# The term u times D of a Mamba block joins the state sum behind state 5 in place of behind the last state

### What does this kernel compute?

```python
# x: (16, 2048, 1024); d_inner 2048; 16 states; 2 sequences on each core
xi, z = split(x @ in_proj_w)
xi    = silu(conv4(xi))                       # u
dt    = softplus(x_dbl[..., :64] @ dt_proj_w + dt_proj_b)
def step(h, xs):
    u_t, dt_t, B_t, C_t = xs
    h = exp(dt_t * A) * h + (dt_t * u_t) * B_t
    return h, sum_n(h * C_t)                  # over 16 states
y = scan(step) + u * D                        # the term u * D
y = y * silu(z)
# then y @ out_proj_w, a sigmoid gate, a layer norm, a top-1 expert layer, a layer norm
```

### What does the change do?

The four products of u times D are issued behind the gather of state 4 (`SKIP = 4`; TensorE does that in the step of state 9) and no more behind that of state 15. The last gather product closes the sum, and its semaphore `s_ymm` is what `gate_y` and the load of u wait for; `s_ygrp` is gone.

```diff
+SKIP = 4
@@ load_u
-                wait(e, s_ygrp, g - 1)
+                wait(e, s_ymm, N * (g - 1))
@@ gather
                     mm = e.matmul(psY[:, hh:hh + 512], ident[:, :],
                                   prod[i % NPR][:, hh:hh + 512],
-                                  start=(n == 0), stop=False)
+                                  start=(n == 0), stop=(n == N - 1))
                 mm.then_inc(s_ymm, 1)
-                if n == N - 1:
+                if n == SKIP:
                     dc = g % NDC
                     for part in range(2):
                         for hh in (0, 512):
-                            mm = e.matmul(psY[:, hh:hh + 512],
+                            e.matmul(psY[:, hh:hh + 512],
                                      diagd[:, dc * 256 + part * 128: ...],
                                      u_sb[g % 2][:, hh:hh + 512],
-                                          start=False, stop=(part == 1))
-                    mm.then_inc(s_ygrp, 1)
+                                     start=False, stop=False)
@@ gate_y
-                e.wait_ge(s_ygrp, g + 1)
+                e.wait_ge(s_ymm, N * (g + 1))
```

More of the change, by code:

```diff
@@ L437, in build_nc @@
         s_ymm = sem("s_ymm")
-        s_ygrp = sem("s_ygrp")
         s_y = sem("s_y")
@@ L1032, in gather @@
                         for hh in (0, 512):
-                            mm = e.matmul(psY[:, hh:hh + 512],
-                                          diagd[:, dc * 256 + part * 128:
-                                                dc * 256 + part * 128 + 128],
-                                          u_sb[g % 2][:, hh:hh + 512],
-                                          start=False, stop=(part == 1))
-                    mm.then_inc(s_ygrp, 1)
+                            e.matmul(psY[:, hh:hh + 512],
+                                     diagd[:, dc * 256 + part * 128:
+                                           dc * 256 + part * 128 + 128],
+                                     u_sb[g % 2][:, hh:hh + 512],
+                                     start=False, stop=False)
             for hh in range(2):
```

### Where does the old version spend its time?

How to read it: one execution, slowest core, us unless ns; L and a number is a source line. 1 busy time by engine, 2 the same in 40 slices (tenths; PEclk the granted TensorE clock), 3 DMA queues, 4 the chain that set the end, 5 groups by cost and what they waited for, 6 DMA issues and landing times.

```text
span 3188.5 us, 56729 instructions; the slowest of 8 cores (3163.3 to 3188.5 us)
## 1 busy us (share of the span) xinstructions
PE 2524.3 (79%) x16928; PEld 1291.1 (40%) x16928; DVE 2880.9 (90%) x1858; ACT 2246.8 (70%) x2984; POOL 2483.0 (78%) x1203
## 2 busy tenths in 40 slices
PE   4757888887778788876888888777788888679998
PEld 1323444444334444443344444433344444334443
DVE  3878999999989999999999999999999999958845
ACT  3447888787778887877788878778667676535532
POOL 1337999999979999999899999898899999933200
PEclk9977999999779999998799999986899999889999
DMA  8923222123131221231222212313656643175641
GB/s 222 286 64 77 60 61 62 51 62 100 54 85 58 61 62 54 62 97 57 83 60 60 62 50 62 96 57 90 175 134 140 157 114 87 50 250 186 208 143 67
DMA packets 298981, 316.23 MB, mean 99 GB/s; under 512 B 119837, under 2 KB 224317, under 8 KB 298239
## 3 DMA queue, kind: packets, MB, share of 16 engines
q1 hardware_dynamic: 294528, 299.49, 33.0%
q0 software_dynamic: 4160, 13.12, 1.4%
HBM read 217.87 MB, written 94.67 MB: 98 GB/s over the span
## 4 chain that ended last, share of the span: by engine, by line
DVE 28%; issue 27%; PE 25%; ACT 9%; DMA 7%; POOL 1%; SPq 1%; DVEq 1%; ACTq 0%; POOLq 0%
DVE hb L1584 20%; PE psb L1009 6%; PE psY L1025 4%; ACT da L1345 3%; PE psG L970 3%; PE psG L924 3%; PE psP L1089 2%; DMA xst<-x_fm 2%; DMA wstage<-w_in 2%; DVE cacc L1500 2%; PE psY L1033 1%; PE psG L941 1%; PE psP L1099 1%; POOL prod L1815 1%; DMA uc<-u_hbm 1%
## 5 line engine op out<-in xcount | busy, mean ns | idle before, releaser
L1815 POOL TENSOR_TENSOR prod<-hb,warena 128x1024 bf16<-128x1024 bf16 x960 | 2064.6, 2179 | 193.4 <-DVE hb L1584 179.3
L1345 ACT ACTIVATE da<-dt,acol 128x1024 f32<-128x1024 f32 x1024 | 1169.7, 1150 | 487.1 <-DVE hb L1584 479.6
L1584 DVE TENSOR_TENSOR_SCAN hb<-da,hstate,psb 128x1024 bf16<-128x1024 f32 x512 | 1155.5, 2323 | 23.1 <-PE psb L1009 17.3
L1584 DVE TENSOR_TENSOR_SCAN hb<-da,psb 128x1024 bf16<-128x1024 f32 x512 | 1127.9, 2265 | 48.6 <-PE psb L1009 41.8
L1009 PE MATMUL psb<-warena,dut 128*128 128x128 bf16 x8192 | 681.3, 231 | 260.3 <-DVE hb L1584 249.2
L1009 PEld LDWEIGHTS psb<-warena,dut 128*128 128x128 bf16 x8192 | 545.2, 103 | 642.3 <-issue 581.1
L1025 PE MATMUL psY<-prod,ident 128*128 128x512 bf16 x2048 | 664.7, 409 | 29.9 <-DVE ybf L1556 26.9
L924 PE MATMUL psG<-xb,wsl 128*128 128x512 bf16 x1536 | 411.3, 392 | 54.6 <-ACT dt L1233 30.0
L924 PEld LDWEIGHTS psG<-xb,wsl 128*128 128x128 bf16 x1536 | 149.8, 100 | 261.6 <-issue 107.6
L941 PE MATMUL psG<-xip,csl 128*128 128x512 bf16 x768 | 206.0, 392 | 27.7 <-ACT dt L1233 13.6
L970 PE MATMUL psG<-xb,wsl 128*128 128x512 bf16 x768 | 191.4, 382 | 7.2 <-ACT dt L1233 3.8
(11 more groups left out here) (135 smaller groups left out, 2588.5 us busy)
## 6 DMA issues: line engine op xcount, KB each, us to landing
wsl<-w_hbm SPq DMA_DIRECT2D x96, 256.0 KB, 2.9
wsl<-y_hbm SPq DMA_DIRECT2D x96, 256.0 KB, 4.3
wstage<-w_in SPq DMA_DIRECT2D x16, 1024.0 KB, 13.9
usb<-u_hbm SPq DMA_DIRECT2D x64, 256.0 KB, 3.1
zsb<-z_hbm SPq DMA_DIRECT2D x64, 256.0 KB, 4.3
y_hbm<-ybf SPq DMA_DIRECT2D x64, 256.0 KB, 3.7
xf<-x_fm SPq DMA_DIRECT2D x16, 1024.0 KB, 10.0
Lt<-x_tm SPq DMA_DIRECT2D x32, 512.0 KB, 9.6
```

The source lines that it names most:

```text
L1345: e.activation(out=da[i % NDA][:, :], in_=dt32[g % 2][:, :], func=AF.Exp, scale=acol[:, dc * 16 + n:dc * 16 + n + 1]).then_inc(s_da, 1)
L1584: e.tensor_tensor_scan(hb[Q % 2][:, (n % GN) * SH:(n % GN + 1) * SH], da[i % NDA][:, :], psb[i % 2][:, :], hstate[:, col:col + 1] if sh el ...
L1815: e.tensor_tensor(prod[i % NPR][:, :], hb[(i // GN) % 2][:, n % GN * SH:(n % GN + 1) * SH], warena[:, 16384 + n * SH:16384 + (n + 1) * SH] ...
```

### What were the times without the change?

| | |
|---|---|
| profiled execution's own time | 3190.05 us |
| its span, slowest core | 3188.5 us |
| VectorE (DVE) busy | 2880.9 us, 90% |
| GpSimd (POOL) busy | 2483.0 us, 78% |
| TensorE (PE) busy | 2524.3 us, 79% |
| ScalarE (ACT) busy | 2246.8 us, 70% |
| granted clock of TensorE, mean | 0.916 |
| scans on VectorE (L1584), 1024 | 2283.4 us busy |
| `gate_y` on VectorE (L1556), 64 | 78.3 us busy, 1224 ns each |
| first gather behind a gate (L1025) idle for it | 26.9 us, 60 times |

### What happened to the run time?

New time over old: 0.9921, so faster.

The changed kernel took 3162.79 us (median of 22 runs, 3154.66 to 3217.81) against 3206.26 us for the kernel before, run again beside it (22 runs). The ratio is 0.9921 with a 95% interval of [0.9894, 0.9949]: 0.8% less time, clear of the noise. Executions of either kernel in which some cores are granted a lower clock take some 50 us longer; the ratio compares only those without it, while the two medians count all executions, and so their quotient (0.986) is lower than the ratio. The profiled execution took 3161.14 us (before: 3190.05 us) with a span of 3159.6 us on core 5 (before: 3188.5 us on core 1). States are counted from 0 here, so the products stand behind the gather of state 4, the fifth one, which the title calls state 5.

A forecast was written before the change was run, and what follows sets the result against it. VectorE was taken to set the pace in the scan stage, its waits for TensorE being winnable. 25 + 5 - 3 = 27 us off 3223.68 us gave 3197 us, put at 3193 us because of earlier runs, range 3150 to 3232 us.

The forecast's parts named there:

- The start of the argument: In the scan stage VectorE sets the pace (13 scans back to back in 28.41 us), so its waits for TensorE can be won.
- The term of 25 us less waiting at the gate: At the gate, 31.3 us of waits in 33 places: short ones go wholly, the longest (3.2 us) partly; gain 25 us.
- The term of 5 us less waiting for psb in the scans behind the gate: Scans' psb waits, 59.1 us, lose 5 us where the late step of state 4 had delayed the next drives.
- The term of 3 us lost in the fuller step of state 9: Products in the step of state 9 mostly fit at the full clock; low-clock blocks lack slack, costing 3 us.
- The slack: Step of state 9: TensorE through the transposes by 618.1 us, next drive at 618.99 us, leaving 0.9 us for the products.
- The danger named: Low clock delays drive 10 and du transposes up to 2 us, or throttling grows; psb waits outweigh the gain: some 3245 us.
- The sum: Whole kernel: 25 + 5 - 3 = 27 us, or 0.8%, off 3223.68 us, giving 3197 us.

### Why was the prediction right, and which of its terms were off?

**The main cause.** In the scan stage VectorE sets the pace. Once in each of the 64 blocks it needs the finished sum of 16 state products from TensorE, for the gate by silu(z), and before the change the four products of u times D (1.03 us from the first start to the last end, 0.86 us of TensorE's time) were done last ahead of it. TensorE came late to that point in about half of the blocks, those in which it had been granted a lower clock just before (figures in the last part): the gate's wait was 31.3 us in 33 places in the profiled execution and is 6.4 us in 6 with the change, 24.9 of the 28.9 us between the two executions. The time fell by 0.8% (ratio 0.9921 [0.9894, 0.9949]). With the products doubled in their old place the gate waited 58.6 us more on the mean over the cores, the profiled spans were 36.1 us longer, and the kernel took 1.9% more (1.2 to 2.7%): most of that wait goes into the time.

**The start of the argument: VectorE sets the pace, so its waits are what can be won.** Right. Leaving the products out altogether gives 0.9913 [0.9876, 0.9949], which can't be told from moving them: behind the gate TensorE's work costs next to nothing here (3.8 us of waits for psb), and its place is what counts. The Trainium skill, page "Perfetto Trace Analysis", section "Optimization Strategy", advises just this reading, to take the gaps of the most contended engine and ask what would end them sooner. The trace agrees: VectorE's gap at the gate shrank by 24.9 us and the profiled execution by 28.9 us, while TensorE's busy time hardly changed (2524.3 and 2513.4 us).

**The term of 25 us less waiting at the gate.** Right in mechanism and in size: 24.9 us between the profiled cores, 23.8 us on the mean of the eight cores (29.5 to 5.7). Of 33 waits 6 are left. In the block that was read the last gather now ends 0.7 us ahead of the scans, and the 0.82 us of waiting are gone.

**The term of 5 us less waiting for psb in the scans behind the gate.** Missed. All waits for psb together were 56.5 us before and 55.9 us after on the mean over the cores, where the prediction's two terms for them come to 2 us less. The gain was expected behind the gate, and there it is absent: the scans of states 4 to 7 waited 4.5 us before and 4.9 us after. The step behind the gate starts with a gather that waits for the gate anyway (26.9 us before, 31.3 us after), so what TensorE gains ahead of the gate it spends waiting at it, and the next drives are no earlier. The scans other than those of states 10 and 11 wait 2.7 us less in all, the largest part of it at state 1 (3.5 to 2.1 us), ahead of the gate.

**The term of 3 us lost in the fuller step of state 9.** About right. On the mean over the cores the scan of state 10 waits for psb 9.1 us against 4.8 us, and that of state 11 0.2 us against 2.4 us: 2 us net. The slack was read from too few rows, though. The prediction had TensorE through the transposes by 618.1 us; those were four of eight, and the other four follow after a wait for ScalarE:

```profile
618.65 0.38 PE L888 MATMUL psG<-ident,du 128*128 128x128 bf16 x4 [0.57 <-ACT zpre L1307]
```

The room for the four products was there all the same, mostly as this pause in the middle of the transposes: with the change the eight transposes run together, and the drive starts 2.18 us behind the one before (613.04 and 615.22 us), as the drives did before the change (616.81 and 618.99 us). That the step has room was tested with eight products there in place of four: 8.2 us more waiting for psb. The step is not needed for the gain, either: with the products directly behind the gate the kernel has 0.9927 [0.9901, 0.9952].

**The danger named: at the low clock the fuller step delays the scans by more than the gate gains, or there is more throttling.** Neither came. The scans of states 10 and 11 wait 2 us more, the gate 23.8 us less, and the mean granted clock was 0.916 before and 0.918 after on the slowest cores.

**The sum and the time.** The sum was 27 us or 0.8%, and it was 0.8%. That it fits so closely is partly luck: the waits for psb gave less than their term, and of the 30.2 us by which the mean span of the cores fell, 5.0 us lie outside VectorE's waits, where the sum has no term. That 3193 us was predicted and 3162.79 us measured lies in the time to start from. The sum was taken off 3223.68 us, the median of three runs, but its terms were read in an execution that took 3190.05 us; 27 us less than that is 3163 us. The range, 3150 to 3232 us, was wide enough to hold both.

**What the prediction left open: how far ahead of the gate is far enough.** One step ahead of the last gather isn't. There the kernel keeps half of the gain, 0.9957 [0.9929, 0.9985], and the gate waits 20.6 us on the mean over the cores. In the block read in that run the four products, four others, the drive and the gather follow each other in the program's order without a gap from 600.06 to 602.82 us, and the gate starts 0.39 us late: where TensorE is behind, a product one step up still delays the last gather. The Trainium skill, page "TensorE: Matmul & The Clock Gate", section "Step-by-step: what each phase is for", states that matmuls stay in program order and that only weight loads are pulled ahead. The order of these rows agrees with it.

**The signal.** Closing the sum with the sixteenth product and waiting for its semaphore, with the products left in their old place, gives 0.9987 [0.9974, 1.0]. A signal behind the sixteenth product is needed once that product ends the sum, and it is no visible part of the gain.

### What carries over to other kernels?

Where an in-order engine with spare time hands a result to the one that sets the pace, the work ahead of the hand-over is dear and the same work behind it is nearly free: four products more cost 1.9% (1.2 to 2.7%) ahead of the gate, and behind it the ratio rose by 0.006 with intervals that overlap, and the profiled spans by 2.8 us against 36.1 us. A term that needs none of the late operands of a sum belongs behind the last hand-over, not just a step up from the next, since an engine that runs late carries work in that stretch to its end. Price such a move by the wait of the waiting instruction itself, a row of the waits view, and not by the busy time of what is moved: 64 times 0.86 us are 55 us of TensorE, and the move took 25 us off the gate's wait.

### What did the runs show of the hardware?

The gate waits where TensorE's clock has been low. In the trace of before, taking for each of the 512 gates (64 on each of 8 cores) the mean granted clock of the 9 us ahead of the end of the scan before it (a stretch picked for this count): in 249 it was under 0.99, and 244 of these gates waited, 0.94 us on the mean; in 263 it was the full clock, and 5 of these waited. With the change 41 of 277 and 1 of 235 wait. With eight products in the old place all wait, 1.89 us after a lower clock and 0.95 us after the full one. The two go together; that the clock is the cause, and not what lowers it, no run tested.

How the low clock comes about in one block: the changed kernel in stretches about the start of this block, core 5 (busy us and count of each engine, then granted clock, DMA share and GB/s):

```profile
core 5: us, PE busy (x) PEld busy (x) DVE busy (x) ACT busy (x) POOL busy (x), PEclk, DMA share, GB/s
586.00:590.00 4.00, 3.45 (x28) 1.72 (x26) 3.51 (x3) 3.97 (x6) 4.00 (x3) 1.00 0.62 199
590.00:594.00 4.00, 0.76 (x4) 0.20 (x3) 4.00 (x3) 4.00 (x7) 3.33 (x2) 1.00 0.24 65
594.00:598.00 4.00, 3.63 (x19) 1.63 (x19) 2.92 (x3) 4.00 (x8) 2.76 (x2) 0.57 0.00 0
598.00:602.00 4.00, 4.00 (x38) 2.46 (x36) 3.41 (x2) 3.99 (x5) 2.65 (x2) 1.00 0.00 0
```

TensorE is busy for 0.76 of 4 us from 590 us on, waiting for ScalarE to empty PSUM, as its rows there show:

```profile
591.25 0.38 PE L879 MATMUL psG<-dtx,wdt 66*128 66x512 bf16 x1 [0.96 <-ACT zpre L1306]
593.90 0.38 PE L879 MATMUL psG<-dtx,wdt 66*128 66x512 bf16 x1 [2.28 <-ACT xip L1254]
...
594.73 1.06 PE L1025 MATMUL psY<-prod,ident 128*128 128x512 bf16 x2
...
598.25 0.59 PE L1025 MATMUL psY<-prod,ident 128*128 128x512 bf16 x2
```

Right behind that pause the granted clock is 0.57 for 4 us, most of it at the lower of the two levels (1.2 GHz, then 2.4 GHz again), and two gather products take 1.06 us in place of 0.59 us. The scan of state 1 waits 0.48 us and that of state 2 1.19 us for it. Over the whole kernel (slowest cores) scans of state 2 have the largest share of the waits for psb, 19.9 us in 22 places before and 20.2 us in 23 after. That ScalarE's late evacuation at the start of a block causes them through the clock is what this block suggests; no run tested it.
